# Four graph layers in one kernel: second pass's scaling moved to ScalarE, projections and low parts reordered

## What was changed

In the second pass the final scaling `normed` moves from VectorE (one tensor_scalar) to ScalarE (two one-column activations and one of 128x384, as in the other attention passes). There, the key projection `("k", 0)` of the second unit is done before the probabilities' transposes and no longer at the unit's end. In all attention passes the output projection takes its matmuls with the high part of the attention output first, and waits for the low part only ahead of the last three. The key weights are loaded, split and used first, then the query weights. In the digcn passes the second group's adjacency is loaded at the start.

```diff
--- before.py
+++ after.py
@@ -256,7 +256,7 @@
             a.sem(x) for x in ("dve_off", "dve_bias", "dve_kb", "dve_sc", "dve_mx", "dve_mn",
                                "dve_sum", "dve_inv", "dve_o"))
         dve_m0, dve_rinv, dve_res, dve_bn, dve_mv, act_nm, ready_y = (
-            a.sem(x) for x in ("dve_m0", "dve_rinv", "dve_res", "dve_bn", "dve_mv", "act_nm", "act_y" if wo else "dve_y"))
+            a.sem(x) for x in ("dve_m0", "dve_rinv", "dve_res", "dve_bn", "dve_mv", "act_nm", "act_y"))
         pool_sub, pool_p, pool_ve, pool_rs, pool_v, pool_xr, pool_res = (
             a.sem(x) for x in ("pool_sub", "pool_p", "pool_ve", "pool_rs", "pool_v", "pool_xr", "pool_res"))
 
@@ -268,7 +268,10 @@
 
 
         AHEAD = (("v", 0), ("v", 1), ("v", 2), ("v", 3), ("k", 0), ("k", 1), ("k", 2), ("q", 0), ("q", 1), ("q", 2))
-        BETWEEN = (((0,), (1,), (2,)), ((3,), (), (4,)), ((5,), (6,), (7,)), ((8,), (9,), ()) if wo else ((8, 9), (), ()))
+        if wo:
+            BETWEEN = (((0,), (1,), (2,)), ((3,), (), (4,)), ((5,), (6,), (7,)), ((8,), (9,), ()))
+        else:
+            BETWEEN = (((0,), (1,), (2,)), ((3, 4), (), ()), ((5,), (6,), (7,)), ((8, 9), (), ()))
         AT_FIRST = range(4, len(AHEAD))
         BANKS = (0, 1) * 5 if wo else (0, 1, 2, 0, 1, 2, 0, 1, 2, 1)
 
@@ -285,7 +288,7 @@
 
         def dead(m):
 
-            return made(groups - 1, 3) if m == 2 else made(groups - 2, 9 - 3 * m)
+            return made(groups - 1, 3) if m == 2 else made(groups - 2, 6 + 3 * m)
 
         def bank_of(pos):
             return (*ps_p, ps_y)[BANKS[pos]]
@@ -498,14 +501,14 @@
                     pe.wait_ge(low_x, rb + KT * (i + 2))
                 rows = xT[par] if kind == "v" else xT[1 - par]
                 if isinstance(i, int) and (i, o) == (0 if kind == "v" else -1, 0):
-                    pe.wait_ge(dve_w, wb + KT * ("qkv".index(kind) + 1))
+                    pe.wait_ge(dve_w, wb + KT * ("kqv".index(kind) + 1))
                 if kind == "v":
                     for c, (l, r) in enumerate(SPLIT):
                         for t in range(KT):
                             last = nc.tensor.matmul(bank[:, :D], rows[:, l, t, o * P:(o + 1) * P], W[2][:, r, t, :],
                                                     start=c + t == 0, stop=c == 2 and t == KT - 1)
                 else:
-                    m = "qk".index(kind)
+                    m = "kq".index(kind)
                     for c, (l, r) in enumerate(SPLIT):
                         for t in range(KT):
                             last = nc.tensor.matmul(bank[:, :], W[m][:, l, t, o * P:(o + 1) * P], rows[:, r, t, :],
@@ -579,8 +582,9 @@
                 pe.wait_ge(act_o, n + 1)
                 if counted(n):
                     pe.wait_ge(dve_res, n)
-                pe.wait_ge(dve_o, n + 1)
-                for c, (l, r) in enumerate(SPLIT):
+                for c, (l, r) in enumerate(((0, 0), (0, 1), (1, 0))):
+                    if l:
+                        pe.wait_ge(dve_o, n + 1)
                     for t in range(KT):
                         last = nc.tensor.matmul(ps_y[:, :D], oT[b][:, l, t, :], W[3][:, r, t, :],
                                                 start=c + t == 0, stop=c == 2 and t == KT - 1)
@@ -744,7 +748,7 @@
 
             def normed(n, count, b):
 
-                if not inside(n, units) or not wo:
+                if not inside(n, units):
                     return
                 act.wait_ge(dve_mv, n + 1)
                 nc.scalar.activation(ln[b][:, 10:11], ln[b][:, 6:7], ACT.Copy, scale=-1.0).then_inc(act_nm, 1)
@@ -913,16 +917,6 @@
                 dve.wait_ge(s_small, 16)
                 dve.wait_ge(dve_bn, n + 1)
                 nc.vector.bn_aggr(ln[b][:, 6:8], ln[b][:, 0:6]).then_inc(dve_mv, 1)
-
-            def normed(n, count, b):
-                if not inside(n, units) or wo:
-                    return
-                dve.wait_ge(pool_rs, n + 1)
-                dve.wait_ge(dve_mv, n + 1)
-                if counted(out_base + 16 * count):
-                    dve.wait_ge(s_out[b], out_base + 16 * count)
-                nc.vector.tensor_scalar(yo[b][:, :], res[b][:, :], ln[b][:, 6:7], ln[b][:, 9:10], ALU.subtract,
-                                        ALU.mult).then_inc(ready_y, 1)
 
             if row_bias_cols or beta is not None:
                 dve.wait_ge(s_small, 16 * n_small)
@@ -954,7 +948,6 @@
                     softmax_max(n, par, s)
                     low_part(n - 2, s % 2)
                     softmax_min(n, s)
-                    normed(n - 3, count, 1 - s % 2)
                     if s == 2:
                         edges(i + 1, pair + (1 if par else 0), 1 - par)
                     softmax_sum(n, s)
@@ -971,7 +964,6 @@
                 if n == units - 2:
                     low_part(n + 1, 1)
                 residual(n, n // 2, n % 2)
-                normed(n, n // 2, n % 2)
 
 
     nc.clear_and_free_semaphores(a.sems)
@@ -1091,7 +1083,8 @@
                     part = nxt.src_x[g - groups, j] if isinstance(g, int) and g >= groups else me.src_x[g, j]
                     sp.dma_start(xa[gpar][32 * j:32 * j + 32, :, :], part).then_inc(s_xa[gpar], 16)
 
-            sp.dma_start(edge[0][:, :, :], adj_g[0]).then_inc(s_edge[0], 16)
+            for b in range(2):
+                sp.dma_start(edge[b][:, :, :], adj_g[b]).then_inc(s_edge[b], 16)
             sp.dma_start(own[:, :], row_biases[SELF].to_broadcast([P, D])).then_inc(s_small, 16)
             for g in range(GPU):
                 for m in (LEFT, RIGHT):
@@ -1119,7 +1112,7 @@
             def group(i, pair, par):
                 for s in range(UNITS):
                     n = i * UNITS + s
-                    if s == 1 and inside(i + 1, groups):
+                    if s == 1 and inside(i + 1, groups) and not (isinstance(i, int) and i == 0):
                         if counted(i):
                             sp.wait_ge(pool_d, i)
                         sp.dma_start(edge[1 - par][:, :, :], adj_g[i + 1]).then_inc(s_edge[1 - par], 16)
@@ -1589,10 +1582,10 @@
     y = out.rearrange("b n d -> (b n) d")
     l0, l1, l2, l3 = (lambda k, layer=layer: ins[f"L{layer}_gnn_{k}"] for layer in range(4))
 
-    w0 = [l0(k) for k in ("Wq", "Wk", "Wv", "Wo")]
-    w1 = [l1(k) for k in ("Wq", "Wk", "Wv")]
+    w0 = [l0(k) for k in ("Wk", "Wq", "Wv", "Wo")]
+    w1 = [l1(k) for k in ("Wk", "Wq", "Wv")]
     w2 = [[l2(m)[k] for m in ("Wl", "Wr", "Ws")] for k in range(2)]
-    w3 = [l3(k) for k in ("Wq", "Wk", "Wv", "Wo")]
+    w3 = [l3(k) for k in ("Wk", "Wq", "Wv", "Wo")]
     ctx = ExitStack()
     shared = Shared(nc, ctx, w0[0], x)
     feeds = [Feed(0, x, w0, True, shared.W, 0, 0, 0), Feed(1, kept[0], w1, False, shared.W, 1, 6, 6),
```

## What the kernel has to compute

```python
x = _layernorm(x + _L0_gnn_ref(x, adj, adj, Wq, Wk, Wv, bv, Wo, bo))    # attention, output projection
x = _layernorm(x + _L1_gnn_ref(x, adj, Wq, bq, Wk, bk, Wv, bv, beta))   # attention, masked by adj > 0, no output projection
x = _layernorm(x + _L2_gnn_ref(x, adj, Wl, bl, Ws, bs, Wr, br, ln_w, ln_b))  # two digcn layers
x = _layernorm(x + _L3_gnn_ref(x, adj, Wq, Wk, Wv, bv, Wo, bo))         # attention, output projection
# an attention layer, 12 heads of 32:
q, k, v = x @ Wq.T, x @ Wk.T, x @ Wv.T + bv        # L1: x @ Wq + bq and so on
p = softmax(q @ k.T * scale + bias)                # per graph and head; bias from adj
out = p @ v                                        # L0 and L3: out @ Wo.T + bo
```

## The kernel as it stood

| what | before |
|---|---|
| median of 3 runs | 2589.92 us |
| the profiled execution's own time, and its span | 2593.09 us, 2591.4 us |
| TensorE matmul busy | 2433.3 us (94%) |
| VectorE, GpSimd, ScalarE busy | 1969.0, 1969.7, 1571.0 us |
| TensorE, VectorE, ScalarE busy in 300 to 360 us (first pass) | 59.22, 44.96, 39.54 us of 60 |
| the same in 780 to 840 us (second pass) | 55.67, 52.84, 37.30 us of 60 |
| the same in 1080 to 1140 us (end of the second pass) | 46.55, 54.37, 34.59 us of 60 |
| the same in 1320 to 1380 us (first digcn pass) | 60.00, 41.08, 29.89 us of 60 |

### Its profile

How to read it: one execution, slowest core, us unless ns; L and a number is a source line. 1 busy time by engine, 2 the same in 40 slices (tenths; PEclk the granted TensorE clock), 3 DMA queues, 4 the chain that set the end, 5 groups by cost and what they waited for, 6 DMA issues and landing times. The chain is left out here.

```text
span 2591.4 us, 64172 instructions
## 1 busy us (share of the span) xinstructions
PE 2433.3 (94%) x21490; PEld 2092.6 (81%) x21490; DVE 1969.0 (76%) x3602; ACT 1571.0 (61%) x3348; POOL 1969.7 (76%) x2127
## 2 busy tenths in 40 slices
PE   7999999996999999969999998999997999999997
PEld 5888888885877777758888887888886888888886
DVE  5777777775888888876777776878886777777776
ACT  5666667664666666634545454666664666666765
POOL 5888888884777777765666565999996888888886
PEclk9999999998999999979999998999998999999998
DMA  8322323224333333225323226344343232222211
GB/s 143 78 64 67 71 69 71 62 58 81 83 78 77 80 82 84 72 62 107 77 61 74 66 55 125 96 104 106 92 104 89 58 79 62 67 71 69 59 53 47
DMA packets 320740, 200.88 MB, mean 78 GB/s; under 512 B 243440, under 2 KB 320624, under 8 KB 320624
## 3 DMA queue, kind: packets, MB, share of 16 engines
q1 hardware_dynamic: 317168, 198.12, 32.8%
q10 hardware_dynamic: 3456, 1.28, 0.3%
HBM read 136.42 MB, written 62.91 MB: 77 GB/s over the span
## 5 line engine op out<-in xcount | busy, mean ns | idle before, releaser
L511 PE MATMUL l_ps_p<-xT,w 128*128 128x512 f32 x2304 | 589.3, 402 | 58.0 <-DVE l_sc L847 23.1
L511 PEld LDWEIGHTS l_ps_p<-xT,w 128*128 128x128 f32 x2304 | 425.3, 190 | 146.8 <-issue 60.3
L1369 ACT ACTIVATE l_hlr<-l_ps_h 64x384 f32<-64x384 f32 x512 | 248.8, 486 | 315.4 <-PE l_ps_h L1294 306.8
L449 POOL TENSOR_TENSOR l_pr<-l_sc,l_st 128x768 f32<-128x768 f32 x192 | 283.4, 1476 | 124.4 <-DVE l_st L854 107.8
L401 POOL TENSOR_TENSOR v<-v,l_bvs 128x768 f32<-128x768 f32 x192 | 362.9, 1890 | 0.0
L864 DVE TENSOR_REDUCE l_st<-l_pr 128x12 f32<-128x768 f32 x192 | 182.8, 952 | 229.9 <-ACT l_pr L732 229.9
L1294 PE MATMUL l_ps_h<-second,xT 128*128 128x384 f32 x1728 | 325.8, 342 | 4.1 <-DVE l_hs L1497 4.0
L1294 PEld LDWEIGHTS l_ps_h<-second,xT 128*128 128x128 f32 x1728 | 300.7, 190 | 35.2 <-issue 17.3
L1217 POOL TENSOR_TENSOR l_hlr<-l_hlr,l_sides 128x768 f32<-128x768 f32 x128 | 236.0, 1843 | 121.6 <-ACT l_hlr L1369 114.0
L1294 PE MATMUL l_ps_h<-w,xT 128*128 128x384 f32 x1728 | 324.1, 341 | 0.0
L1294 PEld LDWEIGHTS l_ps_h<-w,xT 128*128 128x128 f32 x1728 | 299.0, 189 | 30.4 <-issue 27.5
(11 more groups left out here) (135 smaller groups left out, 4519.0 us busy)
## 6 DMA issues: line engine op xcount, KB each, us to landing
rows<-yo SPq DMA_DIRECT2D x256, 192.0 KB, 1.9
xa<-rows SPq DMA_DIRECT2D x256, 192.0 KB, 4.2
l_xr<-rows SPq DMA_DIRECT2D x192, 192.0 KB, 2.4
l_xr<-in_x SPq DMA_DIRECT2D x64, 192.0 KB, 2.5
out<-yo SPq DMA_DIRECT2D x64, 192.0 KB, 1.9
xa<-in_x SPq DMA_DIRECT2D x62, 192.0 KB, 4.2
l_edge<-in_adj SPq DMA_DIRECT2D x80, 128.0 KB, 2.3
raw<-in_L_gnn_Wk SPq DMA_DIRECT2D x12, 144.0 KB, 6.5
```

What stands on the lines that cost most here:

```text
L449: nc.gpsimd.tensor_tensor(pr[b][:, :, :], sc[b][:, :, :], st[b][:, 0, :].unsqueeze(2).to_broadcast([P, HEADS, NODES]), ALU.subtract).then_ ...
L511: last = nc.tensor.matmul(bank[:, :], W[m][:, l, t, o * P:(o + 1) * P], rows[:, r, t, :], start=c + t == 0, stop=c == 2 and t == KT - 1)
L1369: i = nc.scalar.activation(hlr[b][half * NODES:(half + 1) * NODES, g, :], ps_h[m][g * NODES:(g + 1) * NODES, :D], ACT.Copy)
```

## Expected

TensorE, busy 2433 of 2591 us, was taken as the bound, so only its idle time in the three attention passes could be won: 20 + 17 + 6 + 1.5 = 44.5 us, giving 2546 us, 8 times in 10 between 2530 and 2564.

## On the chip

The edit saved 1.5% of the run time.

The changed kernel takes 2551.02 us (median of 4 runs, 2548.41 to 2552.8) against 2590.18 us (4 runs, 2589.85 to 2591.81): a ratio of 0.9847, 95% interval 0.983 to 0.9864, or 39.2 us less. The profiled execution took 2548.41 us with a span of 2546.7 us, the fastest of the four; that of before, with 2593.09 us, lay 2.9 us over its median. So the two spans lie 44.7 us apart, 5.5 us more than the medians.

What follows compares the result with a forecast made beforehand.

Steps and rivals of the forecast that it cites:

- its two terms: Second pass: 17 us net from 16 groups, plus some 6 us from its last 60 us.
- The 20 us: First and last pass: six of nine output projection matmuls run before the low part's wait, 29.6 us in all; 20 us gained.
- The step that failed: Second pass loop: the 1.89 us eviction wait per group disappears, about 0.8 us comes back; net 1.1 us in 16 groups, 17 us.
- The end of the second pass: Last 60 us of the second pass, VectorE busy 54 us: without seven scalings of 1.47 us, some 6 us gained.
- The start: First projection needs one weight matrix, ready some 6 us earlier, but ScalarE splits all three first and two banks are free: 1.5 us.
- The strongest way to the other side: Second pass: ScalarE's scaling and late key eviction cost TensorE 1 us in all 64 units, other gains return; about 2600 us (slower: 0.03).

## Looking back

### Why the prediction was right, and where its terms missed

- **The total.** Forecast were 2546 us within 2530 to 2564; measured were 2551.0 us, 39.2 us less than before (2590.2) where 44.5 were forecast. The direction and the size held. That the total came so near is in part luck: the second pass gave 11 us less than its two terms, and the traces show 9.4 us in the digcn passes, for which there was no term.
- **The main cause is the output projection's order in the first and last pass.** With the low part waited for first again, and all else changed, the kernel took 2572.9 us instead of 2551.0: 21.9 us of the 39.2. Its runs scatter from 2570.0 to 2576.5 us, so 19 to 25 us. Forecast were 20 us, from a wait of 29.6 us for VectorE's low part, by six matmuls (1.17 us) that run before it and cover its pieces of at most 1.0 us in the loops, and some of the longer ones at the ends. In the loops the step was right: the waits there, 9.1 and 8.0 us in the first and the last pass, are gone. But the split was another one. The loops became 12.3 and 11.3 us shorter, in the run with the low part first they are as long as before, and 6.5 of these 23.6 us are not waits: TensorE's busy time for the same matmuls fell by 3.2 us in each loop. The ends, with 12.4 us of the 29.6, gave nothing. There the waits for VectorE (3.0 to 3.8 us each in the first pass) were replaced by waits of up to 3.3 us for GpSimd's probabilities, and the ends became 2.3 and 0.3 us longer. The 20 us were met by one part that was too small and one that did not come.
- **The step that failed: what the second pass would give.** Forecast were 23 us, 17 in the loop and 6 at the end; the trace shows 12.1. The prediction took the gain of the loop for that of the earlier key projection, which should hide a wait of 1.89 us per group for the scores' eviction at a price of 0.8 us. Its sum was too large even so: 1.89 us was the wait of one group, and the list of waits of the kernel before had 23.1 us in 14 pieces for the whole pass, which less 16 times 0.8 leaves 10.3 us. The loop then gave 10.9 us, but not by this step. Runs show the reverse. With the projection put back the kernel took 2547.9 us, 3.1 us less than with it early; with the scaling put back on VectorE it took 2561.0 us, 10.0 us more, and the second pass 530.4 us as against 531.2 before. In the kernel before, VectorE's sequence set the pace, and moving TensorE's work within the group only changed where TensorE waited for it. The loop of 15 groups took 464.4 us before, 463.0 with the projection early and the scaling on VectorE, 453.5 with the scaling off VectorE as well, and 450.9 with the scaling off VectorE and the projection late.
- **Why 89 busy us less on VectorE gave so little.** In three units of four the scaling stood before the sum of the exponentials and filled a wait: in the stretch from 700 to 1000 us, VectorE's wait for the exponential grew from 23.8 to 73.6 us when 57.5 us of scaling left. Only in the third unit of each group, where the adjacency bias is made at this place, did the time between two evictions of scores fall, from 8.65 to 7.56 us; it is 8.64 with the scaling put back. 16 times 1.09 is 17 us at most. The early projection took part of it: TensorE waits 19.9 us in 16 pieces, 1.24 us each where 0.8 were forecast, until the keys are evicted and the probabilities copied, and the time between evictions in the second unit, where this happens, rose from 7.36 to 7.63 us. With the projection put back it is 7.25.
- **The end of the second pass**, forecast to give 6 us because VectorE was busy 54 of 60 us there, gave 1.0 us (50.6 to 49.6 us from the last group's scores to the next pass). The scalings of about 1.5 us went and the wait for the exponential became 2.0 us instead of 0.7: a busy engine, but in step with GpSimd and ScalarE.
- **The start** was forecast at 1.5 us and gave 2.9 by the trace, 3.8 in the timed runs (with the query weights first again the kernel took 2554.8 us, with a range that overlaps that of the changed kernel). The waits were seen rightly: the first projection starts 6.0 us earlier, and the third waits for a bank. Missed was that the first eight or nine matmuls are slow in both kernels: they start 427 ns apart, those from the tenth on 227 ns. That slow stretch now falls into time that was idle. Windows of the kernel before (10 matmuls in the first 4.1 us, 19 in the next), then what the kernel after has:

```profile
17.80:21.90 4.10, 4.04 (x10) 3.25 (x11) 4.10 (x9) 1.41 (x3) 0.00 (x0) 1.00 1.16 267
21.90:26.00 4.10, 4.10 (x19) 3.36 (x19) 0.68 (x2) 2.53 (x4) 0.00 (x0) 1.00 1.10 222
```

```profile
11.80:15.90 4.10, 4.08 (x10) 3.24 (x11) 1.19 (x3) 0.56 (x2) 0.00 (x0) 1.00 1.34 190
```

- **The missing term: the digcn passes.** The prediction had nothing for the adjacency that is loaded early. Between the traces these passes fell by 5.0 and 4.4 us. With the load put back alone the kernel took 2555.8 us, 4.8 more; with it alone in the kernel before, 2587.2 us, 2.5 less than its 2589.7. In the kernel before GpSimd stood idle for 10.1 us until that load had landed, and TensorE 3.1 us behind it, after which its granted clock was 0.50 for 3.4 us. The wait could have been read before: the list of TensorE's waits had 10.6 us in 5 pieces for the rows that GpSimd adds in these passes.
- **The strongest way to the other side**, that ScalarE's scaling and the late eviction of keys cost 1 us more in every unit, did not come: ScalarE went from 37.3 to 46.4 busy us in 60, and the only wait that came with it is the 1.24 us per group, which goes with the early projection: with that put back it is gone.
- **Not settled**: the single contributions (21.9, 10.0, 4.8, 3.8 and -3.1 us, each from undoing one part) add up to 37.4 of 39.2 us, and each is uncertain by 1 to 3 us. Why TensorE's busy time in the loops fell by 3.2 us beyond the waits isn't shown; each form of matmul has the same mean duration before and after, so successive ones must lie closer over one another where no wait parts them. How the 9.4 us of the digcn passes divide is open: timed, the load gives 2.5 to 4.8 us, and 3.4 us at half the clock behind the wait, which only the kernel before has, are worth 1.7 us (an estimate).

### What to carry to other kernels

Before you count an engine's busy time as won, look at what it does next: if the next instruction waits for another engine, the time taken away turns into waiting, up to the length of that wait. Find the units in which no such wait follows, and count only those. And a wait moved from one matmul to another of the same engine brings nothing while the other engine's sequence sets the pace; split a product so that what is ready is computed before the wait, as the output projection does, and the wait is really filled. Count a wait by its total in the list, not by one piece of a timeline times the number of groups.

### What the hardware showed that I had not expected

The scaling on VectorE took 1.47 us in the loop, but 0.48 us for the last three, when GpSimd had nothing running. In the loop it starts 0.2 us after a GpSimd operation of 1.48 us and ends 0.2 us after it. Without it the next VectorE operation takes that place (1.40 us beside GpSimd's 1.47), and the one after that takes 1.95 us beside GpSimd's 1.89, where in the kernel before it took 1.11 beside GpSimd's 1.07. Their shortest durations in the same kernel are 0.30 and 0.48 us. So the duration of these operations in the loop is that of their neighbour on GpSimd, and the unit became shorter by one such neighbour. The forecast had taken 1.47 us for the operation's own cost. The Trainium skill's page "SBUF — State Buffer", section "Who interferes with whom", says that VectorE and GpSimd share one pair of ports to that memory, and that it is held exclusively for a whole instruction; the trace agrees, with the ends 0.2 us apart. No run here moved the two apart.

The first matmuls of the run, 512 columns each, start 427 ns apart and last 628 ns, and from the tenth on they start 227 ns apart and last 389, while the granted clock stands at 1.00 in both rows. In both traces the record of the clock begins only where the starts get closer, 21.6 us into the span before and 15.8 after, with the step to 1.00. Ahead of it nothing is recorded, so the 1.00 of a row there isn't a measurement, and the durations tell the clock. The Trainium skill's page "TensorE: Matmul & The Clock Gate", section "Wait — 56ns, not 53.3ns?", gives 426.7 ns from start to start for 512 columns at 1.2 GHz and 215.7 at 2.4. The 427 ns agree with the lower level; the 227 ns are 11 ns over the figure for the upper one, and they are what this kernel pays.

When TensorE waits less in a pass's loop, its end need not gain. In the last stretch of the first pass, rows of the kernel before and after at the same distance from the last group's scores:

```profile
611.10:619.10 8.00, 4.26 (x56) 3.69 (x53) 3.94 (x10) 3.71 (x9) 6.20 (x7) 0.94 0.19 62
```

```profile
595.88:603.88 8.00, 5.20 (x39) 4.75 (x39) 3.06 (x8) 3.21 (x8) 6.16 (x7) 0.56 0.20 65
```

The granted clock was 0.94 of full speed before and 0.56 after, near its lower level of 1.2 GHz, so that fewer matmuls keep TensorE busy for longer. Over the whole end, from the last group's scores to the next pass, the length goes mostly with the clock and not with the order. With the low part waited for first, three traces have 55.3, 56.7 and 57.6 us at a granted clock of 0.87, 0.83 and 0.75. With the high part first, five have 56.3 us at 0.88, 57.0 and 57.2 at 0.80, and 57.6 twice at 0.76. So the new order gained nothing there at any of these clocks. Its waits sum to 14.3 us, against 15.5 in the kernel before and 12.6 in the run with only the order put back. What made the clock lower in one run than in another is not shown.
